# The projection as matmuls of 64 rows, with the bias product through PSUM and two preparations moved

### What does this kernel compute?

```python
def _L0_conv_ref(z, ...):
    zn = _layer_norm(z, ln_in_g, ln_in_b)
    a = sigmoid(zn @ W_ag + b_ag) * (zn @ W_ap + b_ap)
    b = sigmoid(zn @ W_bg + b_bg) * (zn @ W_bp + b_bp)
    g = sigmoid(zn @ W_g + b_g)
    tri = einsum('...ikc,...jkc->...ijc', a, b)
    return g * (_layer_norm(tri, ln_out_g, ln_out_b) @ W_z + b_z)

x = x + _L0_conv_ref(_gn(x), ...)
x = x + _L1_conv_ref(_gn(x), ...)
```

### Which lines change?

- The projection takes each position from its own 64 rows of `zt` and of the weights: eight matmuls of 64 rows and 160 columns per group in place of four of 128 rows and 320 columns. The two positions of a transposed pair go to the two banks of the group, and `TOKEN_ORDER` in the constants changes the order of the positions to match. `w_pair` and the GpSimd products that fill it are gone.
- VectorE normalises steps 0 to 3 of `y` (0 and 1 before), GpSimd the other four.
- VectorE's part of the gated bias copies the bias into PSUM bank 7, writes its two products to banks 5 and 6 and adds them to `xa` from there. The triangle product waits for these sums before it writes banks 5 and 6.
- GpSimd prepares layer two's weights (`folded(1)`) after layer one's output gates and residuals, not ahead of layer one's low parts.

```diff
 P1 = PG * B
 PJ_STEP = BANK // 2
 D_BUFS = 6
-NORM_DVE = 2
+NORM_DVE = 4
 NORM_LAG = 2
 STD_LAG = 1
 HIGH_LAG, HIGH_FIRST = 3, 5
...
 
 
 ROWS = [GROUPS * (t % GP) + t // GP for t in range(N)]
+
+
+TOKEN_ORDER = (0, 2, 1, 3)
 
 
 def group_ps(g):
...
         w_raw = sb("w_raw", [N, LAYERS, PROJ + 2 * C])
         w_hi = sb("w_hi", [N, LAYERS, PROJ], F16)
         w_lo = sb("w_lo", [N, LAYERS, PROJ], F16)
-        w_pair = sb("w_pair", [N, LAYERS, 2, 2, PROJ], F16)
         w_out = sb("w_out", [N, LAYERS, N])
         b_out = sb("b_out", [N, LAYERS, C])
         xt = sb("xt", [N, M * N])
...
         W_BANK = 3
         PLAIN_BANK = 0
         BUSY_BANK = 1
+        BIAS_BANK = 7
+        gb_bank = [5, 6]
 
 
 
...
                 nc.gpsimd.tensor_copy(b_out[:, L, :], w_raw[:, L, PROJ + C:PROJ + 2 * C]).then_inc(s_w, 1)
                 pool.wait_ge(s_wh, L + 1)
                 nc.gpsimd.tensor_tensor(w_lo[:, L, :], w_raw[:, L, 0:PROJ], w_hi[:, L, :], ALU.subtract).then_inc(s_wl, 1)
-                pool.wait_ge(s_wl, L + 1)
-                for part, w in enumerate((w_hi, w_lo)):
-                    nc.gpsimd.tensor_tensor(w_pair[:, L, part], w[:, L, :].unsqueeze(1).to_broadcast([N, 2, PROJ]),
-                                            half.unsqueeze(2).to_broadcast([N, 2, PROJ]), ALU.mult).then_inc(s_w, 1)
 
             def group_norm(L, k):
                 if k == NORM_DVE:
...
             def gated_bias(L, k):
 
                 if k == 0:
-                    pool.wait_ge(s_w, 4 * (L + 1))
+                    pool.wait_ge(s_w, 2 * (L + 1))
                 pool.wait_ge(s_sig, GROUPS * L + last_group(k) + 1)
                 n = BIAS_POOL * L + k
                 if n >= 2:
...
                     gate_scale(L, k)
                     if k - RESULT_LAG in RESULT_POOL[L]:
                         residual(L, k - RESULT_LAG)
+                if L + 1 < LAYERS:
+                    folded(L + 1)
 
         @block.tensor
         def _(pe):
...
                     last = max(k for k in range(STEPS) if D_BANK + k % D_BUFS in banks)
                     pe.wait_ge(s_zn, STEPS * L + last + 1)
                 for i, p in enumerate(group_ps(g)[::2]):
-                    for part in range(2):
-                        out_pair = ps[:, pj_bank(g) + i, :].rearrange("q (b w) -> q b w", b=2)[:, :, 0:PROJ]
-                        mm = nc.tensor.matmul(out_pair, zt[:, p // 2, :], w_pair[:, L, part],
-                                              start=(part == 0), stop=(part == 1))
+                    for part, w in enumerate((w_hi, w_lo)):
+                        for b in range(2):
+                            rows = slice(2 * C * b, 2 * C * (b + 1))
+                            mm = nc.tensor.matmul(ps[:, pj_bank(g) + b, PJ_STEP * i:PJ_STEP * i + PROJ],
+                                                  zt[rows, p // 2, :], w[rows, L, :],
+                                                  start=(part == 0), stop=(part == 1))
                 mm.then_inc(s_pj, 1)
 
             def channel(c):
...
             def einsum(L, e):
                 if e == 0:
                     pe.wait_ge(s_ab, GROUPS * (L + 1))
+                if e in gb_bank:
+                    pe.wait_ge(s_xb_dve, BIAS_DVE * L + gb_bank.index(e) + 1)
                 for i in range(CE):
                     c = CE * e + i
                     mm = nc.tensor.matmul(ps[:, e, N * i:N * (i + 1)], channel(C + c), channel(c), start=True, stop=True)
...
                 for k in range(STEPS):
                     centre(L, k)
                 keep_busy(BUSY_PROJECT)
-                pe.wait_ge(s_w, 4 * (L + 1))
+                pe.wait_ge(s_w, 2 * (L + 1))
+                pe.wait_ge(s_wl, L + 1)
                 for g in range(GROUPS):
                     project(L, g)
                 for e in range(E_BANKS):
...
                 gate = sig[:, p[0]:p[-1] + 1, 0:VALUES].rearrange("q p (v t) -> q v p t", t=2)
                 nc.vector.tensor_tensor(ab[:, :, g::GROUPS, :], src, gate, ALU.mult).then_inc(s_ab, 1)
 
-            def gated_bias(L, k):
-
-                if k == BIAS_POOL:
-                    dve.wait_ge(s_w, 4 * (L + 1))
-                n = BIAS_DVE * L + k - BIAS_POOL
-                if n >= 1:
-                    dve.wait_ge(s_xb_dve, n)
-                nc.vector.tensor_tensor(gb_dve[:, :, :], sig[:, step_ps(k), 2 * C:GATES],
-                                        b_out[:, L, :].unsqueeze(1).to_broadcast([N, P1, C]), ALU.mult).then_inc(s_gb_dve, 1)
-                dve.wait_ge(s_gb_dve, n + 1)
-                if L == 0:
-                    dve.wait_ge(s_load_xa[k], 16)
-                nc.vector.tensor_tensor(xa_step(k), xa_step(k), gb_dve[:, :, :].rearrange("q (b g) c -> q b (g c)", b=B),
-                                        ALU.add).then_inc(s_xb_dve, 1)
+            def gated_bias(L):
+
+                dve.wait_ge(s_w, 2 * (L + 1))
+                dve.wait_ge(s_ab, GROUPS * (L + 1) - 1)
+                nc.vector.tensor_copy(ps[:, BIAS_BANK, 0:C], b_out[:, L, :]).then_inc(s_b_ps, 1)
+                dve.wait_ge(s_b_ps, L + 1)
+                for i in range(BIAS_DVE):
+                    nc.vector.tensor_tensor(ps[:, gb_bank[i], :].rearrange("q (p c) -> q p c", c=C),
+                                            sig[:, step_ps(BIAS_POOL + i), 2 * C:GATES],
+                                            ps[:, BIAS_BANK, 0:C].unsqueeze(1).to_broadcast([N, P1, C]),
+                                            ALU.mult).then_inc(s_gb_dve, 1)
+                for i in range(BIAS_DVE):
+                    k = BIAS_POOL + i
+                    dve.wait_ge(s_gb_dve, BIAS_DVE * L + i + 1)
+                    if L == 0:
+                        dve.wait_ge(s_load_xa[k], 16)
+                    nc.vector.tensor_tensor(xa_step(k), xa_step(k), ps[:, gb_bank[i], :].rearrange("q (b w) -> q b w", b=B),
+                                            ALU.add).then_inc(s_xb_dve, 1)
 
             def tri_copy(L, e):
                 dve.wait_ge(s_tri, E_BANKS * L + e + 1)
...
                         layer_norm(L, t - NORM_LAG)
                 for g in range(GROUPS):
                     gated(L, g)
-                for k in range(BIAS_POOL, STEPS):
-                    gated_bias(L, k)
+                gated_bias(L)
                 tri_sums(L)
                 tri_rstd(L)
                 for k in range(STEPS):
...
     c = np.zeros((N, C_END), np.float32)
     row = np.arange(N)
     group, ch = row // C, row % C
-    same_group = group[:, None] == group[None, :]
+    same_group = group[:, None] == np.array(TOKEN_ORDER)[group][None, :]
     same_channel = ch[:, None] == ch[None, :]
     c[:, C_ID:C_ID + N] = np.eye(N)
     c[:, C_CENTER:C_CENTER + N] = same_group * (same_channel - 1.0 / C)
     c[:, C_POOL:C_POOL + N] = same_channel / PG
     c[:, C_MASK:C_MASK + PG] = (row % PG)[:, None] == np.arange(PG)[None, :]
-    c[:, C_HALF:C_HALF + 2] = (row // (2 * C))[:, None] == np.arange(2)[None, :]
     return c
 
 
```

More of the change, by code:

```diff
@@ L82 @@
 C_MASK = 3 * N
-C_HALF = C_MASK + PG
-C_END = C_HALF + 2
+C_END = C_MASK + PG
 F_FOLD, F_CENTER, F_ONES = range(3)
@@ L161, in build @@
         gb = sb("gb", [N, 2, P1, C])
-        gb_dve = sb("gb_dve", [N, P1, C])
         tri = y[:, :]
@@ L186, in build @@
         mask = cst[:, C_MASK:C_MASK + PG]
-        half = cst[:, C_HALF:C_HALF + 2]
         ps = ctx.enter_context(nc.psum_tensor("ps", [N, 8, BANK], F32))
@@ L225, in build @@
         s_gb, s_xb = sem("s_gb"), sem("s_xb")
-        s_gb_dve, s_xb_dve = sem("s_gb_dve"), sem("s_xb_dve")
+        s_b_ps, s_gb_dve, s_xb_dve = sem("s_b_ps"), sem("s_gb_dve"), sem("s_xb_dve")
         s_tri, s_tri_copy, s_tri_copy_dve, s_tri_sq = sem("s_tri"), sem("s_tri_copy"), sem("s_tri_copy_dve"), sem("s_tri_sq")
@@ L370, in _ @@
                     group_norm(L, k)
-                if L + 1 < LAYERS:
-                    folded(L + 1)
                 for k in range(STEPS):
```

### What does the profiler show before the change?

One profiled execution on the slowest core, in us unless ns is written; L12 is line 12 of the kernel. 1 busy time (PEld: TensorE's weight loads), 2 busy tenths in 40 slices (PEclk: granted clock), 3 DMA queues, 4 the chain that ended last, 5 costly groups with the idle time before them and its releaser, 6 DMA issues.

```text
span 137.2 us, 2496 instructions
## 1 busy us (share of the span) xinstructions
PE 115.0 (84%) x860; PEld 98.5 (72%) x860; DVE 107.3 (78%) x211; ACT 89.9 (65%) x182; POOL 101.1 (74%) x107
## 2 busy tenths in 40 slices
PE   0498999569999699799998799748999699799950
PEld 0388998227777599699986699525777499789950
DVE  0686389967777888769889769977777897968992
ACT  4020189998899889255654069999998988644410
POOL 4973999779999659468960396869999939819750
PEclk9999999999999999999999999999999999999998
DMA  4999403769800000000000000796500000001464
GB/s 125 321 309 389 167 0 72 175 155 131 88 0 7 0 0 0 0 5 0 0 0 5 0 0 0 167 214 143 95 0 0 2 5 0 0 0 61 177 225 153
DMA packets 20840, 10.95 MB, mean 80 GB/s; under 512 B 17467, under 2 KB 17723, under 8 KB 20828
## 3 DMA queue, kind: packets, MB, share of 16 engines
q1 hardware_dynamic: 20640, 10.69, 29.9%
q10 hardware_dynamic: 188, 0.11, 0.4%
HBM read 4.50 MB, written 2.10 MB: 48 GB/s over the span
## 4 chain that ended last, share of the span: by engine, by line
PE 40%; DVE 24%; ACT 12%; POOL 11%; issue 6%; DMA 4%; SPq 1%; DVEq 0%; POOLq 0%
PE ps L436 21%; POOL zt L346 10%; PE ps L421 5%; DVE ss L687 5%; PE ps L488 5%; DVE bn L662 5%; DVE ps L771 5%; DVE zn L696 4%; DMA xt<-in_xc 4%; PE ps L476 3%; ACT sig L573 2%; ACT hl L567 2%; PE ps L498 2%; ACT L618 2%; PE ps L448 2%
## 5 line engine op out<-in xcount | busy, mean ns | idle before, releaser
L436 PE MATMUL ps<-w_pair,zt 128*128 128x320 f16 x256 | 36.7, 299 | 6.1 <-DVE zn L696 3.3
L436 PEld LDWEIGHTS ps<-w_pair,zt 128*128 128x128 f16 x256 | 24.2, 97 | 18.3 <-issue 9.4
L706 DVE TENSOR_TENSOR ab<-ps,sig 128x256 f32<-128x256 f32 x64 | 27.0, 426 | 9.1 <-ACT sig L573 3.2
L573 ACT ACTIVATE sig<-ps 128x384 f32<-128x384 f32 x64 | 30.7, 492 | 3.0 <-PE ps L436 0.4
L353 POOL TENSOR_TENSOR zn<-sig,zt 128x512 f32<-128x512 f32 x16 | 16.6, 1050 | 7.9 <-DVE zt L761 6.0
L317 POOL TENSOR_TENSOR hl<-zn,hl 128x496 f16<-128x496 f32 x16 | 18.0, 1134 | 5.0 <-ACT hl L567 4.9
L448 PE MATMUL ps<-ab 128*128 128x128 f32 x128 | 15.6, 280 | 2.1 <-DVE ab L706 2.1
L448 PEld LDWEIGHTS ps<-ab 128*128 128x128 f32 x128 | 15.2, 196 | 2.7 <-DVE ab L706 2.7
L488 PE MATMUL ps<-w_out,zn 128*128 128x128 f32 x128 | 17.0, 277 | 0.1
L421 PE MATMUL ps<-cst,y 128*128 128x128 f32 x128 | 16.3, 292 | 0.6 <-DVE y L682 0.6
L312 POOL TENSOR_SCALAR y<-xt,gn_small 128x512 f32<-128x512 f32 x12 | 9.9, 838 | 9.2 <-DVE gn_small L677 9.2
(11 more groups left out here) (72 smaller groups left out, 174.2 us busy)
## 6 DMA issues: line engine op xcount, KB each, us to landing
xt<-in_xc SPq DMA_DIRECT2D x8, 256.0 KB, 5.2
xa<-in_x SPq DMA_DIRECT2D x8, 256.0 KB, 6.9
out<-xa SPq DMA_DIRECT2D x8, 256.0 KB, 2.0
zt<-hl SPq DMA_TRANSPOSE x16, 2.8
cst<-in_consts SPq DMA_DIRECT2D x1, 128.0 KB, 5.8
raw<-in_weights ACTq DMA_DIRECT2D x1, 100.0 KB
cst<-in_consts SPq DMA_DIRECT2D x1, 64.0 KB, 7.1
cst<-in_consts ACTq DMA_DIRECT2D x1, 3.0 KB, 3.7
```

What stands on the lines that cost most here:

```text
L436: mm = nc.tensor.matmul(out_pair, zt[:, p // 2, :], w_pair[:, L, part], start=(part == 0), stop=(part == 1))
L573: nc.scalar.activation(sig[:, p[0]:p[-1] + 1, :], src[:, :, 0:GATES], ACT.Sigmoid).then_inc(s_sig, 1)
L706: nc.vector.tensor_tensor(ab[:, :, g::GROUPS, :], src, gate, ALU.mult).then_inc(s_ab, 1)
```

### How long did it take before?

| | us |
|---|---|
| time, median of 3 runs (range) | 140.32 (139.17 to 140.52) |
| the profiled execution: its own time | 139.02 |
| its span, first to last instruction | 137.2 |
| TensorE matmuls busy, of these the projection | 115.0, 36.7 |
| VectorE busy | 107.3 |
| GpSimd busy | 101.1 |
| ScalarE busy | 89.9 |

### What happened to the run time?

Run time went down by 3.7%.

In one comparison on the same chip the kernel before took 139.75 us and the changed one 133.92 us (133.34 to 134.97): 0.963 of the time before, with a 95% interval of 0.958 to 0.967, or 5.2 us. The ratios in this document compare executions in the faster of two states of the chip, so they can differ from the ratio of two medians. The profiled execution took 134.2 us; its span fell from 137.2 to 132.3 us. The chain of waits is now 30% GpSimd and 16% TensorE, where it was 11% and 40%.

The account below looks back on a forecast made before the run. The prediction took TensorE to bound the projection, with ScalarE's pace next and GpSimd's chain limiting the gain to 2.2 us per layer. Two layers gave 4.4 us, the rest about neutral: 136.1 us, range 134.3 to 139.6.

Parts of the forecast that it names:

- The forecast 4.4 us: GpSimd's adds of the banks, which are on the path, can move by 2.2 us per layer; two layers: 4.4 us.
- The two halves side by side: Projection on TensorE: if the array's halves overlap, a group costs some 0.28 us, plus whatever doubled instructions and weight loads cost.
- ScalarE's 0.41 us per sigmoid: Projection: with TensorE at about half cost per group, ScalarE's 0.41 us per sigmoid becomes the pace.
- the 3.6 that were foreseen at most: End of the projection, at ScalarE's pace: up to 26 x 0.14 = 3.6 us earlier per layer.
- GpSimd's chain of bias products and sums: Ahead of GpSimd's adds: ends at 47.08 us, adds begin at 49.28, so they can move by 2.2 us per layer.
- The bias through PSUM is not on the path: VectorE's bias product: PSUM shortens its 1.52 us, but neither is on the path; counted as about neutral.
- Two more normalised rows on VectorE: VectorE before its sums of squares: 0.69 us each, ending about 80.4 us; 0.21 us of waiting absorbs most; about neutral.
- Layer two's weights prepared later: GpSimd's preparation of layer two's weights: moved later, it falls into GpSimd's idle time; about neutral.

### Why was the prediction right about the gain's source and wrong about the bias?

**The main cause.** The 64-row projection moved the end of the projection ahead of GpSimd's bias chain, and the bias through PSUM kept VectorE out of that chain's way. GpSimd's wait ahead of the first add, 2.2 us in each of two layers, went to nothing: 17.77 us from its first bias product to the first add became 15.55 and 15.56. That is 4.4 of the 4.9 us that the profiled span lost. Neither part does it alone. With the projection alone the kernel took 138.59 us beside 139.0 (0.993), with the bias alone 138.57 (0.995); the whole change took 0.963 of the time before, and 0.962 with VectorE's normalised rows put back to two.

**The time.** Predicted were 136.1 us, from 134.3 to 139.6, against a time before of 140.32. The forecast 4.4 us make 135.9; the 0.2 us more have no term. The ratio of 0.963 on that time is 135.1 us; in the comparison itself the kernel took 133.92 us, just under the range, beside a kernel before at 139.75. The 4.9 us of the profiled span are the 4.4 that were forecast, 0.8 from faster first adds and 0.15 at the start that were not, less 0.45 for the normalised rows. That the 4.4 came in full is in part luck: they needed the bias through PSUM, which was in the change but held to be neutral.

**The two halves side by side: right.** A group was to cost about 0.28 us of TensorE. At full clock a pair of matmuls on different halves took 0.07 us, four pairs 0.28 us; with both on the same half a pair took 0.14 us. The Trainium skill, "TensorEngine Tiling (Array Packing)", section "Key Properties", says that different tiles can execute weight loads and matmuls in parallel; the trace agrees, with 0.07 us against 0.14.

**ScalarE's 0.41 us per sigmoid as the projection's new pace: right in layer two, slower in layer one.** Nine sigmoids late in layer two took 3.66 us, 0.41 each. In layer one 26 took 11.63 us, 0.45 each, because TensorE ran at half clock from about 30 to 36 us. Counted from GpSimd's first bias product, the last sigmoid ended 2.4 us sooner in layer one and 3.3 us in layer two, of the 3.6 that were foreseen at most. The slower pace cost nothing at the end: the copy which the first add needs was done at 46.63 us, 0.28 us before GpSimd came to it.

**GpSimd's chain of bias products and sums lets the adds move by no more than 2.2 us per layer: right.** They moved by 2.22 and 2.21 us. With one step of the bias taken away from GpSimd they began another 0.9 and 0.7 us sooner and then waited for ScalarE's copy again (1.65 and 1.92 us). The time of that kernel, 0.964 of the time before, does not tell it from the whole change.

**"The bias through PSUM is not on the path": wrong.** It was read from the kernel before, where GpSimd had finished its bias products by the time VectorE began its own, or nearly. With the projection ending earlier VectorE's four instructions fall among GpSimd's. With products and sums in SBUF they take turns: with the projection alone three of VectorE's four in each layer took 1.65 to 1.67 us where they take 0.69 undisturbed, GpSimd's up to 1.74 where they take 1.28, and the stretch from first bias product to last add was 2.3 us longer in layer one and 1.5 in layer two than in the kernel after. With one input in PSUM VectorE's take 0.68 to 0.70 us beside GpSimd's unchanged 1.28. The Trainium skill, "SBUF — State Buffer", section "Who interferes with whom", has it that a VectorE instruction with two SBUF inputs contends with a GpSimd instruction that reads SBUF, and that one with at most one SBUF input, outside its two-port modes, does not; these traces agree on both. The sign was already in the profile before: VectorE's first product took 1.52 us and GpSimd's first add 1.66. The prediction took the 4.4 us for granted, and the projection alone does not deliver them: the first add began 1.4 and 1.1 us sooner after GpSimd's first bias product, not 2.2, and by the last add 0.3 and 1.05 us of it were left. Of these 1.35 us, 1.25 went again because TensorE, after a wait of 2.84 us for the last add of layer one, came back at half clock.

**Missed: the first adds.** They fell from 1.66 to 1.28 us, 0.4 us in each layer, again because VectorE's sums no longer stand in their way. The bias alone shows it: the add at 1.28 us with its wait of 2.21 us unchanged.

**Two more normalised rows on VectorE at 0.69 us each, called neutral: mis-sized in layer two.** Four rows took 3.22 us, 0.80 on average. The 0.69 was the mean of two unlike rows: in both kernels the first one, begun before GpSimd's, took 0.55 us, and those beside GpSimd's rows took 0.92 us (before) and 0.92 to 1.00 (after). GpSimd's own took 0.77 us once VectorE's were done and 0.93 to 1.04 beside them. So the first sum of squares began 3.13 us after the first row where it had been 2.42. The stretch to GpSimd's first bias product grew by 0.45 us; with two rows again it was as short as before. In the time of the whole kernel it didn't show (134.53 us with two rows).

**Layer two's weights prepared later: right.** GpSimd prepares them from 68.1 to 69.3 us, ahead of a wait of 5.65 us; from layer one's last add to layer two's first row it takes 21.03 us in both kernels.

### What carries over to other kernels?

When a wait is about to disappear, look at what ran during it on engines that share something, and read their odd durations: an instruction that takes 1.52 us where its twin takes 0.69 is waiting inside. Two changes that are worth 0.7% and 0.5% alone can be worth 3.7% together, so one that shows nothing alone isn't thereby worthless. And a faster engine is worth only the distance to the next chain: here 2.2 us per layer, although TensorE's work per group had halved.

### What did the runs show of the hardware?

- Two matmuls of 64 rows on different halves of the array, into different banks, overlap fully: 0.07 us for a pair of 160 columns at full clock, where a pair on one half takes 0.14, so 0.07 us for each.
- With the 64-row matmuls TensorE's granted clock fell from 2.4 to 1.2 GHz for some 6 us early in each layer's projection; the two kernels with the 128-row ones, the one before and the one with the bias alone, stayed at 1.00 there. From 28 to 30 us TensorE was busy 1.41 us before the change and 1.02 after. Whether the shorter bursts do it is open: with all matmuls on one half TensorE worked from 25.33 to 26.59 us and again from 27.15, as long as before the change (24.77 to 26.02 and from 26.53), and its clock fell at about 27.3 us all the same.
- With all matmuls on one half the clock fell to 1.2 GHz and stayed there to the end of the projection in both layers, though TensorE was busy in all of the time from 35 to 59 us; with both halves at work and no gap from 32 to 36 us it came back at about 36. Why was not tried.
